# A recommendation tower on one core: left factor in PSUM, products ahead of remainders, first tile gathered in two halves

## What was changed

The samples are gathered in units: two halves of tile 0 (64 rows each), then tiles 1 to 3, so there are 195 gathers instead of 156. Each unit is turned at the start of the group ahead of its first one. `ext` is written by ScalarE alone, in another order of its axes. ScalarE copies `left` of each group into PSUM, and the products read it there. Chunk 0 is split like the others. On VectorE the product of chunk c+3 stands ahead of the remainder of chunk c+2. In the layout of the weights one operand of each product is read from PSUM, and the two products go to TensorE one by one instead of through a maximum.

```diff
+UNITS = [(0, 0, TILE // 2), (0, TILE // 2, TILE)] + [(t, 0, TILE) for t in range(1, TILES)]
+NU = len(UNITS)
+def unit_banks(u):
+    _, p0, p1 = UNITS[u]
+    return D * (p1 - p0) // COLS
+def banks_to(u, b):
+    return sum(unit_banks(i) for i in range(u)) + b + 1
+def unit_turned_first(q):
+    for u in range(1, NU):
+        t, p0, _ = UNITS[u]
+        if t * GROUPS + p0 // GB - 1 == q:
+            return u
+    return None
...
-        ext = sb("ext", [P, TURNED, D])
+        ext = sb("ext", [P, D, TURNED])
...
-        ps_tile = bank[6:8]
+        ps_left = bank[6:8]
...
         @block.gpsimd
-            pool.wait_ge(s_ids, 16)
-            for t in range(TILES):
-                if t >= NE:
-                    pool.wait_ge(s_ext_a, t - NE + 1)
-                    pool.wait_ge(s_ext_d, t - NE + 1)
+            pool.wait_ge(s_ids, 48)
+            for u, (t, p0, p1) in enumerate(UNITS):
+                if u >= NE:
+                    pool.wait_ge(s_ext, 3 * (u - NE + 1))
                 for f in range(NF):
                     nc.gpsimd.indirect_dma_start(
-                        out=emb[:, t % NE, f * D:(f + 1) * D], out_offset=None, in_=A[f"tbl_{f}"],
-                        in_offset=bass.IndirectOffsetOnAxis(ap=ids[:, t, f:f + 1], axis=0),
-                    ).then_inc(s_gather_early[t] if f < EARLY else s_gather[t], 16)
+                        out=emb[0:p1 - p0, u % NE, f * D:(f + 1) * D], out_offset=None, in_=A[f"tbl_{f}"],
+                        in_offset=bass.IndirectOffsetOnAxis(ap=ids[0:p1 - p0, u, f:f + 1], axis=0),
+                    ).then_inc(s_gather_early[u] if f < EARLY else s_gather[u], 16)
...
+            def take_left(q):                                   # ScalarE
+                act.wait_ge(s_left_in[q % NL], 48 * (q // NL + 1))
+                if q >= 2:
+                    act.wait_ge(s_prod, (q - 1) * CHUNKS)
+                nc.scalar.copy(ps_left[q % 2][0:R, :], left[q % NL][0:R, :]).then_inc(s_left_ps, 1)
...
             def multiply(c):                                    # VectorE
...
                 nc.vector.tensor_tensor(right[rc % NR][0:R], right[rc % NR][0:R],
-                                        left[q % NL][0:R, :].unsqueeze(1).to_broadcast([R, 2, COLS]),
+                                        ps_left[q % 2][0:R, :].unsqueeze(1).to_broadcast([R, 2, COLS]),
                                         ALU.mult).then_inc(s_prod, 1)
...
             for q in range(GS):
                 for i in range(CHUNKS):
                     c = q * CHUNKS + i
-                    if i == 0 and turns_first(q):
-                        extend_d(q // GROUPS + 1)
-                        take_turned_d(q // GROUPS + 1)
+                    late = unit_turned_first(q) and i > 0
+                    if not late:
+                        multiply(c + 3)
                     split_lo(c + 2)
+                    if i == 0 and unit_turned_first(q):
+                        take_turned_d(unit_turned_first(q))
...
-                    multiply(c + 3)
+                    if late:
+                        multiply(c + 3)
...
             def layer1(c):                                      # TensorE
                 q, i = divmod(c, CHUNKS)
                 x = x_bank(q)[:, :]
-                if i == 0:
-                    if q >= 2:
-                        pe.wait_ge(s_x1, q - 1)
-                    pe.wait_ge(s_prod, c + 1)
-                    nc.tensor.matmul(x, wr_plain[:, :], prod0[q % 2][:, :], start=True, stop=False).then_inc(s_l1, 1)
-                    return
+                r = R if i else ROWS0
+                if i == 0 and q >= 2:
+                    pe.wait_ge(s_x1, q - 1)
...
                 for n, k in enumerate(tiles_of(i)):
-                    nc.tensor.matmul(x, wr[:, k, 1, :], hi[0:R, n, :], start=False, stop=False)
-                    nc.tensor.matmul(x, wr[:, k, 0, :], hi[0:R, n, :], start=False, stop=False)
+                    nc.tensor.matmul(x, wr[0:r, k, 1, :], hi[0:r, n, :], start=(k == 0), stop=False)
+                    nc.tensor.matmul(x, wr[0:r, k, 0, :], hi[0:r, n, :], start=False, stop=False)
...
             def meet(k2):                                       # VectorE
-                nc.vector.tensor_tensor(place[k2 % 2][0:r, :], met[0][0:r, :], met[1][0:r, :], ALU.max).then_inc(s_place, 1)
+                    last = nc.vector.tensor_tensor(to.rearrange("p (k i m) -> p k i m", k=STEP, i=3),
+                                                   windows(onehot[0:r, a, :], BACK, (0, STEP), (STEP, 3), (1, NF)),
+                                                   windows(ps_onehot[0:r, b * WIN:(b + 1) * WIN], 0,
+                                                           (1, STEP), (0, 3), (1, NF)), ALU.mult)
```

More of the change, by code:

```diff
@@ L57, in tiles_of, with right_index, right_chunk @@
     return (0,) if i == 0 else (2 * i - 1, 2 * i)
-def split_index(c):
+def right_index(c):
     return c // CHUNKS * (CHUNKS - 1) + max(c % CHUNKS - 1, 0)
-def split_chunk(rc):
+def right_chunk(rc):
     return rc // (CHUNKS - 1) * CHUNKS + 1 + rc % (CHUNKS - 1)
-def turns_first(q):
-    return q % GROUPS == GROUPS - 1 and q < GS - 1
+UNITS = [(0, 0, TILE // 2), (0, TILE // 2, TILE)] + [(t, 0, TILE) for t in range(1, TILES)]
[11 more added lines that the diff above has]
+    return None
 L2_SHARE = 6
@@ L90, in turn_entries @@
 def turn_entries():
-    return [entry for q in range(GS) for entry in [("e", q, 0)] + [("z", q, j) for j in range(SUB)]]
+    unit = [[("unit", u, b) for b in range(unit_banks(u))] for u in range(NU)]
+    group = [[("e", q, 0)] + [("z", q, j) for j in range(SUB)] for q in range(GS)]
+    out = unit[0]
+    for q in range(GS):
+        u = unit_turned_first(q)
+        out = out + (unit[u] if u else []) + (group[q - 1] if q else [])
+    return out + group[GS - 1]
 def field(m):
@@ L156, in cin_tower @@
         w0_mirror = spare[:, KT * O:2 * KT * O]
-        met = [spare[:, 2 * KT * O + p * STEP * R:2 * KT * O + (p + 1) * STEP * R] for p in range(2)]
         w0_parts = spare_hi[:, 0:2 * KT * O].rearrange("p (k h o) -> p k h o", h=2, o=O)
-        place = [spare_lo[:, p * STEP * R:(p + 1) * STEP * R] for p in range(2)]
+        place = [spare_lo[:, p * STEP * R:(p + 1) * STEP * R] for p in range(3)]
         bank = [ctx.enter_context(nc.psum_tensor(f"bank{n}", [P, 512], F32)) for n in range(8)]
@@ L190, in cin_tower @@
         s_w0_lo = sem("s_w0_lo")
-        s_met = sem("s_met")
+        s_twice = sem("s_twice")
         s_place = sem("s_place")
@@ L197, in cin_tower @@
         s_ones = sem("s_ones")
[L198 to L201, removed]
+        s_gather_early = [sem(f"s_gather_early{u}") for u in range(NU)]
+        s_gather = [sem(f"s_gather{u}") for u in range(NU)]
+        s_ext = sem("s_ext")
         s_turn = sem("s_turn")
@@ L206, in cin_tower @@
         s_right_in = [sem(f"s_right_in{p}") for p in range(NR)]
+        s_left_ps = sem("s_left_ps")
         s_prod = sem("s_prod")
@@ L234, in _ @@
         def _(sp):
-            sp.dma_start(ids[:, :, :], A["ids"].rearrange("(t p) f -> p t f", p=P)).then_inc(s_ids, 16)
+            for u, (t, p0, p1) in enumerate(UNITS[0:2]):
+                sp.dma_start(ids[0:p1 - p0, u, :], A["ids"][t * TILE + p0:t * TILE + p1, :]).then_inc(s_ids, 16)
+            sp.dma_start(ids[:, 2:NU, :], A["ids"][TILE:B, :].rearrange("(t p) f -> p t f", p=P)).then_inc(s_ids, 16)
             sp.dma_start(sel[:, :, :], A["sel"][0:NF, :, :].bitcast(BF16)).then_inc(s_sel, 16)
-            sp.dma_start(sel_m[:, :], A["sel_m"][0:NF, :].bitcast(BF16)).then_inc(s_sel, 16)
+            for j0, j1, f0 in ((0, BACK, NF - BACK), (BACK, BACK + NF, 0), (BACK + NF, WIN, 0)):
+                sp.dma_start(pick[:, j0:j1], A["sel_m"][0:NF, f0:f0 + j1 - j0].bitcast(BF16)).then_inc(s_sel, 16)
             sp.dma_start(w0, A["w0"].rearrange("p k o -> p (k o)")).then_inc(s_w0, 16)
@@ L261, in load_right @@
                 t, g = divmod(q, GROUPS)
-                rc = split_index(c)
+                rc = right_index(c)
                 if rc >= NR:
-                    sp.wait_ge(s_lo, rc - NR + 1)
+                    sp.wait_ge(s_lo, right_chunk(rc - NR) + 1)
                 for n, k in enumerate(tiles_of(i)):
@@ L268, in _ @@
             for q in range(GS):
-                if q % GROUPS == 0:
-                    sp.wait_ge(s_turned_a, 2 * (q // GROUPS + 1))
-                    sp.wait_ge(s_turned_d, 2 * (q // GROUPS + 1))
+                for u, (t, p0, _) in enumerate(UNITS):
+                    if q == t * GROUPS + p0 // GB:
+                        sp.wait_ge(s_turned_a, banks_to(u, unit_banks(u) - 1) // 2)
+                        sp.wait_ge(s_turned_d, banks_to(u, unit_banks(u) - 1) // 2)
                 load_left(q)
@@ new lines, in _, with take_turned @@
+                        in_offset=bass.IndirectOffsetOnAxis(ap=ids[0:p1 - p0, u, f:f + 1], axis=0),
```

(174 more changed lines are left out.)

19 lines of the change are left out of this document (7 added, 12 removed).

## What the kernel has to compute

```python
e = stack([tbl_f[ids[:, f]] for f in range(39)], axis=1)      # 512 x 39 x 16
X0 = Xi = e
for W in (W0, W1):                                            # (39*39, 128), (39*128, 128)
    z = einsum('bmd,bnd->bdmn', X0, Xi).reshape(512, 16, -1)
    Xi = einsum('bdp,po->bod', z, W); res.append(Xi)
z = sum(concatenate(res, axis=1), axis=-1)                    # 512 x 256
h = maximum(concatenate([z, dense_ctx], 1) @ W_top1 + b_top1, 0)
y = maximum(h @ W_top2 + b_top2, 0) @ W_top3
```

## The kernel as it stood

| | us |
|---|---|
| median of 2 runs | 327.88 |
| the profiled execution, its own time | 327.3 |
| its span | 325.5 |
| PE (TensorE) busy | 243.2 (75%) |
| DVE (VectorE) busy | 187.7 (58%) |
| POOL (GpSimd) busy | 184.8 (57%) |
| ACT (ScalarE) busy | 122.5 (38%) |
| POOL's share of the chain that ended last | 56% |

### Its profile

How to read it: one execution, slowest core, us unless ns; L and a number is a source line. 1 busy time by engine, 2 the same in 40 slices (tenths; PEclk the granted TensorE clock), 3 DMA queues, 4 the chain that set the end, 5 groups by cost and what they waited for, 6 DMA issues and landing times.

```text
span 325.5 us, 3358 instructions
## 1 busy us (share of the span) xinstructions
PE 243.2 (75%) x1176; PEld 183.0 (56%) x1176; DVE 187.7 (58%) x243; ACT 122.5 (38%) x190; POOL 184.8 (57%) x160
## 2 busy tenths in 40 slices
PE   0866200428968439859995989799888979999997
PEld 0355100405646237537784866488677647887696
DVE  0979201226777817677774578777657777776200
ACT  1400100112336215536432644645255654645502
POOL 5878777788888877788887787887700000000000
PEclk9999999955597956997999899699979999999999
DMA  7900000066743003874600276542006663300000
GB/s 226 374 6 6 6 6 8 6 181 206 229 122 116 4 7 98 230 206 120 201 7 5 58 213 205 168 142 77 5 20 210 202 191 97 109 2 1 0 2 0
DMA packets 21978, 33.16 MB, mean 102 GB/s; under 512 B 5522, under 2 KB 8146, under 8 KB 21834
## 3 DMA queue, kind: packets, MB, share of 16 engines
q1 hardware_dynamic: 16970, 31.67, 30.4%
q0 software_dynamic: 4992, 1.29, 3.6%
HBM read 6.10 MB, written 0.00 MB: 19 GB/s over the span
## 4 chain that ended last, share of the span: by engine, by line
POOL 56%; issue 18%; DVE 10%; PE 7%; ACT 6%; DMA 1%; POOLq 1%; ACTq 0%
POOL emb L287 56%; DVE right L458 5%; ACT prod_hi L325 5%; PE bank L628 3%; DVE diag L477 3%; DVE prod_lo L468 2%; PE bank L574 1%; ACT z_sb L340 1%; POOLq L101 1%; DVE prod L453 1%; DMA emb<-in_tbl,ids 1%; PE bank L645 1%; DMA ids<-in_ids 1%; PE bank L731 1%; PE bank L618 1%
## 5 line engine op out<-in xcount | busy, mean ns | idle before, releaser
L287 POOL DMA_INDIRECT emb<-in_tbl,ids x156 | 184.6, 1183 | 49.8 <-issue 47.2
L468 DVE TENSOR_TENSOR prod_lo<-right,prod_hi 117x1024 fp32r<-117x1024 f32 x48 | 60.1, 1252 | 50.1 <-ACT prod_hi L325 50.1
L325 ACT CAST prod_hi<-right 117x1024 fp32r<-117x1024 f32 x48 | 50.2, 1046 | 96.7 <-DVE right L458 96.7
L458 DVE TENSOR_TENSOR right<-right,left 117x1024 f32<-117x1024 f32 x48 | 58.2, 1213 | 2.5 <-DMA right<-turned 2.5
L592 PE MATMUL bank<-prod_hi,wr 117*128 117x512 f32 x96 | 52.6, 548 | 3.5 <-ACT prod_hi L325 3.5
L618 PE MATMUL bank<-diag,x_sb 128*128 128x320 f32 x128 | 42.5, 445 | 15.4 <-ACT z_sb L340 10.8
L574 PE MATMUL bank<-ident,ext 128*123 128x128 f32 x64 | 15.9, 435 | 36.6 <-DVE ext L436 36.6
L340 ACT COPY z_sb<-bank 128x320 f32<-128x320 f32 x64 | 41.2, 750 | 1.0 <-PE bank L618 1.0
L593 PE MATMUL bank<-prod_hi,wr 117*128 117x512 f32 x96 | 41.5, 433 | 0.0
L628 PEld LDWEIGHTS bank<-z_sb,w 128*128 128x128 f32 x312 | 38.0, 193 | 4.6 <-issue 1.4
L628 PE MATMUL bank<-z_sb,w 128*128 128x128 f32 x312 | 38.7, 276 | 0.8 <-ACT z_sb L340 0.8
(11 more groups left out here) (65 smaller groups left out, 187.0 us busy)
## 6 DMA issues: line engine op xcount, KB each, us to landing
right<-turned SPq DMA_DIRECT2D x96, 234.0 KB
left<-turned SPq DMA_DIRECT2D x48, 78.0 KB
emb<-in_tbl,ids POOLq DMA_INDIRECT x156, 2.4
w<-in_w SPq DMA_DIRECT2D x1, 2496.0 KB, 9.3
wt<-in_wt SPq DMA_DIRECT2D x2, 512.0 KB
right<-in_w SPq DMA_DIRECT2D x1, 448.0 KB, 3.4
right<-in_w_mirror SPq DMA_DIRECT2D x1, 448.0 KB, 4.7
ids<-in_ids SPq DMA_DIRECT2D x1, 78.0 KB, 2.0
```

Source lines behind the costliest of these rows:

```text
L287: nc.gpsimd.indirect_dma_start(out=emb[:, t % NE, f * D:(f + 1) * D], out_offset=None, in_=A[f"tbl_{f}"], in_offset=bass.IndirectOffsetOnA ...
L325: nc.scalar.copy(prod_hi[rc % NH][0:R], right[rc % NR][0:R]).then_inc(s_hi, 1)
L458: nc.vector.tensor_tensor(right[rc % NR][0:R], right[rc % NR][0:R], left[q % NL][0:R, :].unsqueeze(1).to_broadcast([R, 2, COLS]), ALU.mult ...
L468: nc.vector.tensor_tensor(prod_lo[rc % NH][0:R], right[rc % NR][0:R], prod_hi[rc % NH][0:R].bitcast(F32), ALU.subtract).then_inc(s_lo, 1)
```

## Measured

The kernel now needs 13.6% more time.

The changed kernel takes 372.83 us (median of 2 runs, 372.66 to 372.99), 1.136 times the kernel before (95% interval 1.132 to 1.141): slower by 45 us. The prediction was 318 us, 301 to 339.

A forecast was written before the change was run, and what follows sets the result against it. The prediction took the kernel as bound first by GpSimd's gathers, then by a serial tail. Its terms, 3 + 80 + 151 + 2.3 for landing + 82, summed to 318 us, range 301 to 339.

The forecast's parts named there:

- start of the first gather: Start of the kernel on GpSimd: 3 us pass before the gathers begin.
- 78 gathers of tile 0: Tile 0 in two halves: 64-row gathers at 0.70 us plus 0.32 between, 80 us for 78 instead of 39 gathers.
- 117 gathers of the other tiles: Tiles 1 to 3: products reading PSUM stop holding gathers, 1.29 us each, 151 us instead of about 174.
- landing: After the last gather's start: 2.3 us until its data has landed.
- tail: After the last gather's landing: five groups remain, 6 us off the 89.3, leaving 83; the sum takes 82.
- The prediction's other way out: Tile 0: a gather's 0.94 us ignores rows; halves take 102 us, end about 340 us; chance of slower 0.24.
- remainders still can: Gathers on GpSimd: remainders on VectorE can still hold them up once products read PSUM; no separate size given.
- hide the rounding: Each group: issuing the next product ahead of the remainder hides 1.05 us of rounding, three times a group.

## Review

### Why the prediction was wrong

The prediction was 318 us (301 to 339), faster; the kernel took 372.83 us, 1.136 times the time before. The main cause is the split of tile 0's gather into two halves of 64 rows. With tile 0 gathered whole and all else of the change kept, the kernel took 328.82 us, 1.002 times the time before; with the halves alone put into the kernel before, it took 374.72 us in one run, 46.9 us more. A gather of 64 rows takes 0.90 us and one of 128 rows 0.94, both with 0.30 us to the next, so 39 more of them are 39 x 1.20 = 47 us. GpSimd issues them one after another ahead of all later tiles, so all later work starts later: the chain that ended last runs over the gathers until tile 2's have landed at 218.4 us, and over the work on the tiles from there. The Trainium skill (DMA: Bandwidth & Descriptors, the section on the anatomy of a DMA on the gpsimd path) says of descriptor generation that many descriptors can be emitted before their extra cost shows; the trace agrees, 64 rows more cost 0.04 us.

Term by term, as the prediction added them:

| term | predicted | measured |
|---|---|---|
| start of the first gather | 3 us | 4.5 us |
| 78 gathers of tile 0 | 80 us | 99.9 us (4.5 to 104.4) |
| 117 gathers of the other tiles | 151 us | 169.4 us (104.4 to the last start, 273.8) |
| landing | 2.3 us | 2.3 us |
| tail | 82 us | 94.4 us |
| sum | 318 us | 370.5 us, the span |

The text of the prediction says 83 us for the tail and its sum takes 82.

**The halves.** The step that failed was putting a 64-row gather at 0.70 us, halfway between "in proportion to its rows" and "not at all". No row of before had a smaller gather. The prediction's other way out named the mechanism, a gather's time that does not depend on its rows, and put the end at 340 us; that is right in kind, and 33 us short, because the next two terms were missed as well. Its 102 us for the halves is 78 x 1.31, where its rows give 78 x (0.94 + 0.30) = 97; the measured 99.9 contain five gathers of the second half that were held by VectorE. What the early first half bought is small: TensorE does one group and then nothing from 80 to 105 us, since the second half must be turned in the next group.

**The other gathers.** The prediction said that products reading PSUM would stop holding gathers, at 1.29 us each. They did stop, but the remainders took over: a gather that starts in a remainder takes 1.96 us, as one in a product did before. 12 and 11 of the 39 gathers of the last two tiles took over 1 us, against 12 of 39 in each of the last three tiles before. With the remainders reading PSUM too, every gather of the last three tiles took 0.94 us. So the mechanism was right. That "remainders still can" hold a gather was said, and 1.29 us leaves 0.05 us a gather for it over the 1.245 of a free one; measured, the 117 gathers came 1.45 us apart. The left factor in PSUM is not idle, though: with tile 0 whole and the products reading SBUF in the new order, the kernel took 362.6 us instead of 328.8, since gathers were then held through several operations in a row. Before, with the old order, no gather took over 2.56 us. So it seems to pay for a cost that the new order brings; the changed kernel with the old order and products from SBUF was not run.

**The tail.** It was to shrink by 6 us and grew by 5, from 89.3 to 94.4. All of that lies ahead of the last turn, TensorE's transposition of the tile gathered last: `ext`, which VectorE wrote in 0.48 us right after the landing, now waits 2 us for ScalarE to end its copies of `z` and takes 3.6 us until the turn starts. From the turn to the end nothing changed, 88.6 us before and 88.8 after, so there gain and cost cancel. The gain: the new order does hide the rounding. With tile 0 whole and the old order put back, the kernel took 341.06 us, so the order is worth 12.2 us, 3.9 of them after the last turn. Two things take it back. The fourth split chunk lengthens the series that the order shortens: with the old order a group takes 13.9 us from one `x1t` copy to the next instead of 12.7, of which the rounding and the remainder of chunk 0 are 0.63 + 0.69 = 1.32 us, and the kernel is 4.2% slower than before. And TensorE now sets more of the time: the chain after the change is 29% TensorE where it was 7%. It is also slower there, with a mean granted clock of 0.93 in the last 89 us where it was 0.98. It is busy 3.0 of the 8 us from 276 us and 2.8 of the 4 us from 308 us; from 312 to 316 us it is granted 0.50 of full speed, the 1.2 GHz level, and one matmul of the first layer takes 0.43 us on the chain instead of 0.23 (windows view: length, busy us of PE, PEld, DVE, ACT, POOL, each with its count of instructions, PEclk, DMA share, GB/s):

```profile
312.00:316.00 4.00, 4.00 (x14) 3.31 (x14) 1.27 (x3) 1.69 (x4) 0.00 (x0) 0.50 0.70 225
```

**What the sum left out.** It added up gathers as if they alone set the pace of a tile. With tile 0 whole and no gather of the other tiles held (the remainders replaced by products that read PSUM), the changed kernel still needed 61 us for a tile, more than the 59 us before, and took 323.07 us, while its last gather started 31 us earlier. So free gathers in tiles 1 to 3 alone would not have brought the time near 300. How the 61 us divide among the turn, ScalarE and TensorE was not tried.

### What to carry to other kernels

Splitting a gather to start sooner cost here by the number of instructions, hardly by rows: look for two sizes of the same instruction in a trace, and where there is one size only, take its whole duration as the likely case. When an operand is moved to free a port, list every operation that still holds it. And before counting on a faster feeder, ask what one tile takes when the feeder is free: here 61 us against the feeder's 48.6.

### What the runs showed of the hardware

- A gather that starts in a VectorE operation with two SBUF operands as a rule ends 0.8 us after that operation, whether product (134.51 us before) or remainder (247.95 us after); one that meets an operation with an operand in PSUM takes 0.94 to 0.96 us. The Trainium skill (SBUF — State Buffer, the section on SBUF's two separate sides) describes it: VectorE and GpSimd share a port pair under an exclusive lock; a VectorE operation with two SBUF inputs takes it against a GpSimd operation that reads SBUF, and whichever starts second waits for the whole instruction. The traces agree where the gather, whose row ids lie in SBUF, meets a single operation.
- Not expected: when such operations follow each other without a gap, a gather can wait for several of them. With tile 0 whole and the products reading SBUF, one was held through six, for 6.75 us; the longest took 8.16 us, against 2.47 us with the left factor in PSUM. The 39 gathers of a tile then took about 72 us. Others in the same run got through after the first of two such operations (1.97 us at 72.11 us); what decides it stays open.
